# Statistics one unit further ahead and the power one slot later in a four-engine pipeline

**Trace summary.** One profiled execution on the slowest core, in us unless ns is written; L12 is line 12 of the kernel. 1 busy time (PEld: TensorE's weight loads), 2 busy tenths in 40 slices (PEclk: granted clock), 3 DMA queues, 4 the chain that ended last, 5 costly groups with the idle time before them and its releaser, 6 DMA issues.

```text
span 4579.8 us, 107029 instructions
## 1 busy us (share of the span) xinstructions
PE 4382.3 (96%) x36300; PEld 4268.9 (93%) x36300; DVE 4403.5 (96%) x9464; ACT 3625.5 (79%) x5378; POOL 3677.0 (80%) x2704
## 2 busy tenths in 40 slices
PE   7898897999999998999999989999999899999998
PEld 6777786999999998999999989999999899999998
DVE  7999998999999999999999999999999999999999
ACT  5777775788888876888888868888888688888886
POOL 4676665788888886888888868888888688888886
PEclk9999997999999999999999999999999899999999
DMA  1222223000000001000000020000000100000001
GB/s 57 70 69 69 72 69 112 9 0 0 0 0 0 0 9 64 0 0 0 0 0 0 0 73 0 0 0 0 0 0 0 37 0 0 0 0 0 0 0 37
DMA packets 87702, 85.51 MB, mean 19 GB/s; under 512 B 4720, under 2 KB 87536, under 8 KB 87664
## 3 DMA queue, kind: packets, MB, share of 16 engines
q1 hardware_dynamic: 87664, 85.08, 5.9%
HBM read 51.51 MB, written 33.55 MB: 19 GB/s over the span
## 4 chain that ended last, share of the span: by engine, by line
PE 81%; DVE 11%; issue 6%; POOL 1%; DVEq 1%; ACT 0%; DMA 0%; SPq 0%; POOLq 0%; ACTq 0%
PE ps L488 57%; PE ps L506 19%; PE ps L519 3%; DVE x_sb L678 3%; DVE nmx L703 1%; DVE x_st L739 1%; PE ps L435 1%; DVE g_st L748 1%; DVE hn L723 1%; DVE mxl L698 1%; DVE state L813 1%; DVE state L784 1%; DVE neg L731 0%; PE ps L470 0%; DVE st L803 0%
## 5 line engine op out<-in xcount | busy, mean ns | idle before, releaser
L379 POOL TENSOR_TENSOR state<-state,th 128x1024 f32<-128x1024 f32 x960 | 2313.3, 2410 | 499.7 <-ACT th L613 499.7
L488 PE MATMUL ps<-w_hi,g_hi 128*128 128x256 f32 x7680 | 2230.3, 290 | 2.8 <-DVE g_lo L793 2.8
L488 PE MATMUL ps<-w_lo,g_hi 128*128 128x256 f32 x7680 | 2144.8, 279 | 0.0
L488 PE MATMUL ps<-w_hi,g_lo 128*128 128x256 f32 x7680 | 2141.7, 279 | 0.0
L813 DVE SCALAR_TENSOR_TENSOR state<-ps,rstd,c_bc 128x256 f32<-128x256 f32 x3840 | 1585.8, 476 | 122.8 <-POOL rstd L372 112.1
L593 ACT ACTIVATE g_hi<-ps 128x1024 fp32r<-128x1024 f32 x960 | 988.7, 1030 | 699.2 <-PE ps L506 699.2
L488 PEld LDWEIGHTS ps<-w_hi,g_hi 128*128 128x128 f32 x7680 | 1455.7, 190 | 3.2 <-DVE g_lo L793 3.2
L488 PEld LDWEIGHTS ps<-w_lo,g_hi 128*128 128x128 f32 x7680 | 1458.1, 190 | 0.0
L488 PEld LDWEIGHTS ps<-w_hi,g_lo 128*128 128x128 f32 x7680 | 1453.6, 189 | 0.0
L803 DVE BATCH_NORM_STATS2 st<-state 128x6 f32<-128x512 f32 x1920 | 1256.5, 697 | 0.0
L506 PE MATMUL ps<-ident,state 128*128 128x128 f32 x7680 | 1017.8, 276 | 91.9 <-issue 56.0
(11 more groups left out here) (81 smaller groups left out, 2847.5 us busy)
## 6 DMA issues: line engine op xcount, KB each, us to landing
xin<-in_x SPq DMA_DIRECT2D x64, 256.0 KB, 2.7
xres<-in_x SPq DMA_DIRECT2D x64, 256.0 KB, 2.6
x_scratch<-xres SPq DMA_DIRECT2D x64, 256.0 KB, 2.2
x_sb<-x_scratch SPq DMA_DIRECT2D x32, 512.0 KB, 8.7
out<-x_sb SPq DMA_DIRECT2D x32, 512.0 KB, 2.9
gw<-in_L_gnn_W SPq DMA_DIRECT2D x1, 256.0 KB, 2.6
a_bc<-in_L_gnn_a SPq DMA_DIRECT2D x1, 256.0 KB, 4.0
adj_i<-in_adj SPq DMA_DIRECT2D x1, 256.0 KB, 4.3
```

Source lines behind the costliest of these rows:

```text
L379: nc.gpsimd.tensor_tensor(state[:, u], state[:, u], th[:, j % TR], ALU.add).then_inc(f_u, 1)
L488: last = nc.tensor.matmul(ps[:, q + t // 2, t % 2 * C:(t % 2 + 1) * C], g[:, r, t, c], w[:, c], start=(n == 0), stop=(n == len(parts) - 1))
```

**Timings so far.**

- time, median of 3 runs: 4585.1 us (4578.45 to 4588.18)
- the profiled execution: 4581.57 us, its span 4579.8 us
- mean granted TensorE clock: 0.977 of full speed
- TensorE busy: 4382.3 us, 96%
- VectorE busy: 4403.5 us, 96%
- ScalarE busy: 3625.5 us, 79%
- POOL busy: 3677.0 us, 80%
- chain that ended last: TensorE 81%, VectorE 11%, issue 6%, POOL 1%

**Computes.**

```python
def _layernorm(x, w, bias):
    mu = jnp.mean(x, axis=-1, keepdims=True)
    var = jnp.mean(jnp.square(x - mu), axis=-1, keepdims=True)
    return (x - mu) * jax.lax.rsqrt(var + EPS) * w + bias
def step(h, _):
    h = h + 0.01 * jnp.tanh(h)
    h = h * jax.nn.sigmoid(h)
    h = _layernorm(h, ln_w, ln_b)
    h = jnp.einsum('bsc,dc->bsd', h, W) + b
    return (h, None)
...
x = x + _L0_gnn_ref(_layernorm(x, axis=-1), adj, L0_gnn_W, L0_gnn_a)
x = x + _L0_ffn_ref(_layernorm(x, axis=-1), L0_ffn_ln_w, L0_ffn_ln_b, L0_ffn_W, L0_ffn_b)
```

**Change tried.**

`stats` in VectorE's slot m is that of unit m+4 in place of m+3, with one more unit ahead of the loop. POOL's add of epsilon and power for the pair that ends with unit n stand in its slot n+5, between the additions of units n+4 and n+5, in place of slot n+4, between those of n+3 and n+4.

```diff
             def slot(k, j, live):
-                if live(4) and (j - 4) % 2 == 1:
-
-                    n, u = k * UNITS + j - 4, (j - 4) % UNITS
+                if live(5) and (j - 5) % 2 == 1:
+
+                    n, u = k * UNITS + j - 5, (j - 5) % UNITS
                     pair = slice(u - 1, u + 1)
                     pool.wait_ge(f_bn, n + 1)
...
-            scan_slots(pool, SLOTS, UNITS, (0, 4), slot)
+            scan_slots(pool, SLOTS, UNITS, (0, 5), slot)
...
-            for m in range(3):
+            for m in range(4):
                 stats(0, m)
                 if m < 2:
                     rest(0, m)
...
-                        if not (isinstance(k, int) and k * UNITS + u + 3 >= SLOTS):
-                            stats(k * UNITS, u + 3)
+                        if not (isinstance(k, int) and k * UNITS + u + 4 >= SLOTS):
+                            stats(k * UNITS, u + 4)
```

**Estimate beforehand.** The prediction took a closed chain over two slots as the bound: 480 pairs at 11.48 us instead of 7.86 add 1738 us, giving 6,320; with 80 us for batch ends and clock, 6,400 us, range 6,250 to 6,750.

**Outcome.** Run time went up by 46.6%.

The changed kernel takes 6718.93 us, median of 4 runs (6716.8 to 6726.03), against 4585.49 us for the kernel before, also of 4 runs: 1.4659 times as long, 95% interval 1.4633 to 1.4684. That is 2,133 us more.

A forecast was written before the change was run, and what follows sets the result against it.

The forecast's parts named there:

- The closed chain over two slots: Feed-forward loop: transposes, tanh, addition, power, new state and g_lo follow one another once per pair of slots, 11.48 us against 7.86.
- the chain is set by the order in which POOL's queue holds its work: POOL takes the power in order with its additions; behind unit n+4's addition, it waits for the tanh behind unit n+1's transposes.
- That the early statistics bring nothing: VectorE's statistics moved up one unit remove nothing from the chain, because the power did not wait for them.
- The way to a faster kernel that the prediction named: Late statistics, not POOL's order, held the power: kernel near 4,480 us; faster by over 0.2% was given 0.02.
- The term that was mis-sized: 80 us added for work at the ends of batches and for less clock granted at times to an idle TensorE.
- the 6,320 of the chain: Kernel time with the loop's longer chain alone: 480 pairs at 11.48 in place of 7.86 us, 1738 us more.
- TensorE would be idle for a third of the time: On the new chain TensorE stands idle for a third of the time and may be granted less clock at times.

**Why the prediction held in direction and cause, and which term was too small.**

**The main cause.** The power of a pair of units, moved behind one more of POOL's additions, makes VectorE's new state wait for an addition that itself waits for the transposes of two units before. This closes a chain through all four engines, and a pair of slots takes 12.32 us in place of 7.86. With the power put late alone the kernel took 6720.45 us; with the statistics taken early alone it took 4584.39 us, the same as before (ratio 0.9995, interval 0.9986 to 1.0005). The changed kernel with both took 6718.93 us against 4585.49.

**The closed chain over two slots.** The prediction said that transposes, g_hi, tanh, addition, power, new state and g_lo now follow one another once for each pair of slots, and from the durations of the trace of before it worked out 11.48 us. In the changed kernel a pair with TensorE at full clock takes 11.45 us. This held link by link: from the start of the transposes to the end of the tanh 4.30 us against 4.27, from the addition to the end of the power 4.35 against 4.35, from the new state to the end of g_lo 2.53 against 2.52. So did the reading that the chain is set by the order in which POOL's queue holds its work. With half of each addition left out, which makes one 1.09 us shorter, a pair at full clock took 10.34 us, shorter by one addition although there are two in a pair, and the kernel took 5902.66 us. Of the 816 us saved, one addition a pair explains 524; the other 292 fit a mean clock of 0.959 in place of 0.892, which was not run by itself.

**Why the kernel before did not pay this.** There the power stood behind the addition of one unit earlier, so the same links ran from the transposes of unit n to those of unit n+3, three slots and not two. These 11.5 us and one more slot of TensorE work, 3.8 us, are 15.3 us for four slots. Two pairs took 15.35 us (the new states that wait for the power start at 2402.51, 2410.22 and 2417.86). TensorE's own work fills the same time: in the loop of the kernel before it was busy for 3702.96 of 3780 us, as the windows view of that kernel shows.

```profile
800.00:4580.00 3780.00, 3702.96 (x31662) 3670.89 (x31662) 3651.54 (x6855) 3057.32 (x3828) 3159.30 (x1916) 0.99 0.02 7
```

So the old order had almost nothing in hand: a chain over three slots cost nothing beside a full TensorE, and over two it sets the pace. This is worked out from the trace and was not tested alone.

**That the early statistics bring nothing.** The prediction said that the power did not wait for the statistics but for POOL's queue. Run alone, the early statistics left VectorE's wait for the power at 110.4 us, 112.1 before. The way to a faster kernel that the prediction named, 4,480 us, did not exist for this reason. Nor could so much have been had there: with TensorE busy for 3702.96 of the loop's 3780 us, a TensorE that never waited would have saved at most 77 us.

**The term that was mis-sized.** For the ends of the batches and for a lower TensorE clock together the prediction allowed 80 us; 399 us would have been right (6,719 less the 6,320 of the chain). No row stood behind the 80. With the idle time of TensorE filled by 24 matmuls a pair, whose results were overwritten, the kernel took 6385.37 us. So 65 us of the 399 are the ends of the batches and small remainders, and 334 us are the clock. A count of the pairs in the trace of the changed kernel gives the same: of 479 pairs, 130 took under 11.8 us, 11.47 on average, and 316 took 12 to 14 us, 12.54 on average, which makes 316 x 1.07 = 338 us. The prediction had seen that TensorE would be idle for a third of the time (it was idle for 28% of the loop) and that this might cost clock, but it gave that a part of 80 us without pricing one slow pair. The eight transposes and the twelve matmuls ahead of the subtraction stand before the tanh on the chain, and a slow pair took 12.62 us, 1.17 more than a fast one; with every pair slow that would be about 560 us. The measured time was 31 us below the upper end of the range. That it still lay inside is owed to the width of the range and not to this term.

**What the clock did.** In the changed kernel TensorE is idle for about 3.4 us in each pair (1650.5 us over 480 pairs). Behind one gap of 3.28 us the granted clock fell to 0.50, the lower of its two levels (1.2 GHz), 0.7 us after TensorE had taken up its work, and behind the next, of 3.33 us, it stayed at 1.00 (2.4 GHz); over the loop it was 0.89. At the lower level matmuls started 0.21 us apart, at full clock 0.115. The Trainium skill, "TensorE: Matmul & The Clock Gate", Part 1, describes two levels, 1.2 and 2.4 GHz, with idle time leading to the lower one. By these levels the spacing should about double at the lower one; the trace has 0.21 against 0.115 us, 1.9 times, and a mean like 0.89 is then a mix of the two.

**What to carry to other kernels.**

In a loop of several engines that each walk the slots in a fixed order, write down for a moved instruction which instruction now stands ahead of it in its queue, and follow that one's wait until it comes back to the start. The length of this cycle, divided by the slots it spans, bounds the time of a slot from below; moving one short instruction across one neighbour can change the number of slots from three to two. Here that made the kernel take 1.47 times as long, although the engine whose queue it was had been busy for only 80% of the span. Where the cycle leaves TensorE idle, add the slower clock for the TensorE work that stands on the cycle.

**What the runs showed of the hardware that was not expected.**

More work on TensorE made the kernel faster: 11,520 additional matmuls in its idle time took 334 us off, because the mean granted clock rose from 0.892 to 0.982. The idle time that lowered the clock was short: gaps of about 3.4 us, between stretches of 8 to 9 us of dense matmuls. The clock fell after some of these gaps and not after others, although the gaps were alike (3.28 us before the slow stretch, 3.33 us before the fast one); no run here shows what separates them. The fall did not come in the gap either: the granted clock was 1.00 from 2814.00 to 2817.20, while TensorE was idle, 0.96 in the first 0.7 us of the transposes, and 0.50 from 2818.00 to 2821.20, while it was busy throughout. With the half addition, where TensorE was busy for 77% of the span, the mean clock was 0.959.

The Trainium skill, "GPSIMD Engine Reference", section 3.1, gives 4497 ns for a POOL tensor_tensor addition of 2048 float32 elements in each partition. Here 1024 elements took 2369 ns and 512 took 1278 ns, about half and a little over a quarter of that. The two durations make 2.13 ns for each element and about 190 ns besides; by these an estimate for 2048 elements is 4551 ns, so the trace agrees with the page within about 1%.
